# Graph layer with top-k filter: last 512 rows finished in two halves, the overflow flag made between them, the branch put ahead of the wait for stores

**Profiler page.** How to read it: one execution, slowest core, us unless ns; L and a number is a source line. 1 busy time by engine, 2 the same in 40 slices (tenths; PEclk the granted TensorE clock), 3 DMA queues, 4 the chain that set the end, 5 groups by cost and what they waited for, 6 DMA issues and landing times.

```text
span 1021.1 us, 9126 instructions
## 1 busy us (share of the span) xinstructions
PE 1001.5 (98%) x3311; PEld 441.4 (43%) x3311; DVE 931.0 (91%) x459; ACT 926.1 (91%) x481; POOL 807.4 (79%) x1075
## 2 busy tenths in 40 slices
PE   9999999999999999999999999999999999999995
PEld 6543444444444444444444444444444444444442
DVE  0899999999999989899998999999899999989992
ACT  6799989989898998989899898999989899899993
POOL 6497989888997988798797888888789788878301
PEclk9999999999999999999999999999999999999998
DMA  9988988989898988989888897988889798888501
GB/s 316 348 288 289 319 298 283 306 271 318 264 311 290 296 290 279 311 260 309 291 280 280 289 320 243 312 294 279 282 284 316 248 314 294 280 293 293 199 1 32
DMA packets 167711, 282.57 MB, mean 277 GB/s; under 512 B 83056, under 2 KB 100080, under 8 KB 167664
## 3 DMA queue, kind: packets, MB, share of 16 engines
q0 software_dynamic: 147456, 269.03, 78.8%
q1 hardware_dynamic: 19632, 12.73, 4.1%
q10 hardware_dynamic: 576, 0.20, 0.1%
HBM read 277.17 MB, written 4.19 MB: 276 GB/s over the span
## 4 chain that ended last, share of the span: by engine, by line
PE 85%; DVE 7%; issue 3%; DMA 2%; ACT 2%; POOL 1%; SPq 0%; POOLq 0%
PE acc L560 78%; PE work L545 6%; DVE a_tiles L330 3%; DVE t_tiles L339 3%; DMA a_tiles<-in_adj 1%; ACT t_tiles L421 1%; POOL a_tiles L654 1%; PE acc L568 1%; DMA g_sb<-in_x 1%; DVE a_tiles L332 0%; ACT a_tiles L399 0%; DVE stats L309 0%; DVE y_sb L304 0%; SPq L258 0%; DVE o_sb L373 0%
## 5 line engine op out<-in xcount | busy, mean ns | idle before, releaser
L560 PE MATMUL acc<-t_tiles,g_sb 128*128 128x512 f32 x2048 | 896.2, 595 | 5.2 <-ACT t_tiles L421 5.1
L654 POOL DMA_DIRECT2D a_tiles<-in_adj x1024 | 748.4, 739 | 154.3 <-PE work L545 88.6
L560 PEld LDWEIGHTS acc<-t_tiles,g_sb 128*128 128x128 f32 x2048 | 383.7, 190 | 493.3 <-issue 483.1
L339 DVE STREAM_TRANSPOSE t_tiles<-a_tiles 128x4096 f32<-128x4096 f32 x128 | 568.1, 4439 | 30.0 <-ACT a_tiles L399 28.9
L421 ACT ACTIVATE t_tiles<-t_tiles 128x4096 f32<-128x4096 f32 x128 | 461.8, 3608 | 61.6 <-DVE t_tiles L339 61.0
L399 ACT ACTIVATE a_tiles<-a_tiles 128x4096 f32<-128x4096 f32 x104 | 375.1, 3606 | 0.0
L332 DVE TENSOR_SCALAR a_tiles<-a_tiles 128x4096 f32<-128x4096 f32 x104 | 234.6, 2256 | 0.0
L330 DVE SCALAR_TENSOR_TENSOR a_tiles<-a_tiles 128x4096 f32<-128x4096 f32 x24 | 105.2, 4385 | 28.3 <-DMA a_tiles<-in_adj 28.3
L545 PE MATMUL work<-a_tiles,fold_bf 128*32 128x512 bf16 x960 | 65.4, 390 | 1.3 <-issue 1.3
L632 POOL TENSOR_TENSOR o_sb<-y_sb,mean 128x512 f32<-128x512 f32 x15 | 27.1, 1804 | 39.1 <-DVE var_eps L324 38.8
L545 PEld LDWEIGHTS work<-a_tiles,fold_bf 128*32 128x32 bf16 x960 | 19.8, 94 | 53.0 <-issue 37.8
(11 more groups left out here) (51 smaller groups left out, 122.6 us busy)
## 6 DMA issues: line engine op xcount, KB each, us to landing
a_tiles<-in_adj POOLq DMA_DIRECT2D x1024, 256.0 KB, 4.8
x_sb<-in_x SPq DMA_DIRECT2D x16, 256.0 KB, 2.9
out_dram<-o_sb SPq DMA_DIRECT2D x16, 256.0 KB, 3.3
g_sb<-in_x SPq DMA_DIRECT2D x3, 1024.0 KB, 10.3
g_sb<-in_x SPq DMA_DIRECT2D x4, 256.0 KB, 4.1
eye_sb<-in_eye ACTq DMA_DIRECT2D x1, 64.0 KB, 3.4
wp_sb<-in_L_gnn_W_proj ACTq DMA_DIRECT2D x1, 64.0 KB, 3.7
wg_sb<-in_L_gnn_W_gcn ACTq DMA_DIRECT2D x1, 64.0 KB, 5.9
```

Source lines behind the costliest of these rows:

```text
L339: V.transpose(t_tiles[:, k % T_RING, :].rearrange("p (b i r) -> p i b r", i=STRIPS, r=32), a_chunk(k).rearrange("p i (b r) -> p i b r", r= ...
L560: ins = T.matmul(acc[:, g % 2, :], g_sb[:, c, b, :], t_tiles[:, k % T_RING, b * GROUP:(b + 1) * GROUP], start=(c == 0 and b == 0), stop=(c ...
L654: pool.dma_start(a_tiles[32 * q + j:32 * q + 32:4, n % A_RING, :, :], strips[j::4, :, at:at + RUN]).then_inc(a_loaded[n % A_RING], 16)
```

**Starting point.**

| what | before |
|---|---|
| time, median of 3 runs | 1023.24 us |
| profiled execution: its time, and its span in the trace | 1022.84 us, 1021.1 us |
| busy: PE, DVE, ACT, POOL | 98%, 91%, 91%, 79% |
| L332, cut at zero on DVE, one chunk | 2256 ns |
| L399, square on ACT, one chunk | 3606 ns |
| L560, PE, one of the two passes of a 128 x 512 product | 595 ns (they overlap: 48 in 21.03 us) |
| L568, PE, one of the four transpositions back | 4 in 0.66 us at the end |
| granted clock of PE over the span | 0.997 |

**Reference program.**

```python
sim = jnp.tanh(adj * adj)
filt = sim * (adj > 0)
vals, idx = jax.lax.top_k(filt, 350)          # of each row
new_adj = zeros.at[rows, idx].set(where(keep, vals, 0.0))
h2 = jnp.tanh(x @ W_proj + b_proj)
feat = jax.nn.relu(new_adj @ (h2 @ W_gcn) + b_gcn)
out = _layernorm(x + feat, axis=-1)
```

**Change tried.** The last group's products go into two accumulators of 256 columns each. The last chunk is taken for the first half, then, behind the two small products of the bounds, for the second half, with the first half's transposition back and the turn of the bounds in the middle. Relu, addition of `x`, statistics, power, scaling and store of the last group are made by halves. The flag is computed ahead of the second half's addition. The engines wait for the final stores inside or behind the branch instead of ahead of it. In the last group, the fourth chunk's square moves from DVE to ACT (DVE keeps the cut), and ACT counts a chunk in two pieces, 4 and 12 strips, instead of four of 4. Two constants are loaded late into a free slot of `t_tiles`, and the weights share memory with `junk`.

```diff
+FEW = STRIPS // TILES
+HALF = GROUP // 2
...
+        last_acc = (acc[:, (GROUPS - 1) % 2, 0:HALF], work[:, 5, 0:HALF])
...
-        on_vector = [k % ON_VECTOR == 0 or k < HEAD or LAST <= k < ALL - 1 for k in range(ALL)]
+        on_vector = [k % ON_VECTOR == 0 or k < HEAD or LAST <= k < ALL - 1 and k % 4 != 3 for k in range(ALL)]
...
+                if g == GROUPS - 1:
+                    sp.wait_ge(used, T_RING + ALL - 3)
+                    for dst, src in ((same_row_sb, same_row), (same_fold_sb, same_fold)):
+                        sp.dma_start(dst, src).then_inc(same_loaded, 16)
...
-            sp.wait_ge(o_ready, GROUPS)
-            sp.dma_start(out_rows[0], o_sb[:, :].rearrange("p (t d) -> p t d", t=TILES)).then_inc(o_stored, 16)
+            for half in range(2):
+                sp.wait_ge(o_ready, GROUPS + half)
+                tiles = slice(2 * half, 2 * half + 2)
+                sp.dma_start(out_rows[0, :, tiles, :], o_sb[:, half * HALF:(half + 1) * HALF]
+                             .rearrange("p (t d) -> p t d", t=2)).then_inc(o_stored, 16)
...
+            def add_half(half):
+                dve.wait_ge(feat_turned, GROUPS + 1 + half)
+                cols = slice(half * HALF, (half + 1) * HALF)
+                V.tensor_tensor(y_sb[:, cols], work[:, 2 + half, cols], x_sb[:, cols], ALU.add).then_inc(y_ready, 1)
+                dve.wait_ge(y_ready, GROUPS + 2 + half)
+                for t in range(2 * half, 2 * half + 2):
+                    V.bn_stats(stats[:, t, :], y_sb[:, t * D:(t + 1) * D]).then_inc(stats_ready, 1)
+                moments(stats_ready, STEPS + 6 * half + 2, slice(2 * half, 2 * half + 2), mv_ready)
+
+            def scale_half(half):
+                dve.wait_ge(norm_step, 2 * GROUPS - 1 + half)
+                for t in range(2 * half, 2 * half + 2):
+                    ins = V.tensor_scalar(o_sb[:, t * D:(t + 1) * D], y_sb[:, t * D:(t + 1) * D], mean[:, t:t + 1],
+                                          rstd[:, t:t + 1], ALU.subtract, ALU.mult)
+                ins.then_inc(o_ready, 1)
...
             V.tensor_reduce(bound_max[:, :], bound[:, :], AX.X, ALU.max).then_inc(bound_step, 1)
-
-            finish(GROUPS - 1)
-            dve.wait_ge(norm_step, 2 * GROUPS - 1)
-            dve.wait_ge(o_stored, 16 * (GROUPS - 1))
-            for t in range(TILES):
-                ins = V.tensor_scalar(o_sb[:, t * D:(t + 1) * D], y_sb[:, t * D:(t + 1) * D], mean[:, t:t + 1],
-                                      rstd[:, t:t + 1], ALU.subtract, ALU.mult)
-            ins.then_inc(o_ready, 1)
+            add_half(0)
             dve.wait_ge(bound_turned, 1)
             V.tensor_reduce(bound_all[:, :], work[0:1, 0, 0:D], AX.X, ALU.max).then_inc(bound_step, 1)
             dve.wait_ge(bound_step, 4)
             V.tensor_scalar(over_i[:, :], bound_all[:, :], TOP + 0.5, None, ALU.is_gt).then_inc(flag_ready, 1)
+            add_half(1)
+            dve.wait_ge(o_stored, 16 * (GROUPS - 1))
+            scale_half(0)
+            scale_half(1)
 
             dve.wait_ge(flag_ready, 1)
             over = dve.value_load(over_i[0:1, 0:1])
-            dve.wait_ge(o_ready, GROUPS)
             with dve.If(over > 0):
+                dve.wait_ge(o_ready, GROUPS + 1)
                 exact_rows(dve, V, moments)
...
-                many = STRIPS // TILES
-                for t in range(TILES):
-                    if c * TILES + t >= 2:
-                        act.wait_ge(a_counted, c * TILES + t - 1)
-                    S.activation(junk[:, t % 2], a_chunk(k)[:, t * many:(t + 1) * many, :], ACT.Sign,
-                                 accum_out=a_count[:, c, t:t + 1]).then_inc(a_counted, 1)
+                for part, strips in enumerate((slice(0, FEW), slice(FEW, STRIPS))):
+                    if c + part >= 1:
+                        act.wait_ge(a_counted, 2 * c + part)
+                    S.activation(junk[:, 0:strips.stop - strips.start, :], a_chunk(k)[:, strips, :], ACT.Sign,
+                                 accum_out=a_count[:, c, part:part + 1]).then_inc(a_counted, 1)
...
-            relu(GROUPS - 1)
+            act.wait_ge(feat_turned, GROUPS)
+            for half in range(2):
+                act.wait_ge(used, T_RING + ALL + half)
+                cols = slice(half * HALF, (half + 1) * HALF)
+                S.activation(feat[:, cols], last_acc[half], ACT.Relu, bias=bg_sb[:, :])\
+                    .then_inc(feat_ready, 1)
 
             act.wait_ge(flag_ready, 1)
             over = act.value_load(over_i[0:1, 0:1])
-            act.wait_ge(o_stored, 16 * GROUPS)
             out_tiles = out.rearrange("(t p) d -> t p d", p=D)
             with act.If(over > 0):
+                act.wait_ge(o_stored, 16 * (GROUPS + 1))
...
+            act.wait_ge(o_stored, 16 * (GROUPS + 1))
...
+            for k in range(ALL - LEAD, ALL - 1):
+                multiply_last_group(k)
+            multiply_half(ALL - 1, 0, 0, BLOCKS)
             pe.wait_ge(f_counted, 4 + COUNTS)
-            pe.wait_ge(a_counted, TILES * CHUNKS)
-            T.matmul(work[:, 4, 0:CHUNKS * TILES], same_row_sb[:, :], a_count[:, :, :].rearrange("p c t -> p (c t)"),
+            pe.wait_ge(a_counted, 2 * CHUNKS)
+            pe.wait_ge(same_loaded, 32)
+            T.matmul(work[:, 4, 0:CHUNKS * 2], same_row_sb, a_count[:, :, :].rearrange("p c t -> p (c t)"),
                      start=True, stop=True).then_inc(bound_mm, 1)
-            T.matmul(work[:, 5, 0:COUNTS], same_fold_sb[:, :], f_count[:, :], start=True, stop=True).then_inc(bound_mm, 1)
-            turn_back(GROUPS - 1)
+            T.matmul(work[:, 4, D:D + COUNTS], same_fold_sb, f_count[:, :], start=True, stop=True).then_inc(bound_mm, 1)
+            multiply_half(ALL - 1, 1, 0, BLOCKS // 2)
+            turn_back_half(0)
             pe.wait_ge(bound_step, 3)
             T.transpose(work[0:1, 0, 0:D], bound_max[:, :], eye_sb[:, :]).then_inc(bound_turned, 1)
+            multiply_half(ALL - 1, 1, BLOCKS // 2, BLOCKS)
+            turn_back_half(1)
...
-            pool.wait_ge(mv_ready, GROUPS)
-            G.tensor_tensor(rstd[:, :], var_eps[:, :], minus_half[:, :], ALU.pow).then_inc(norm_step, 1)
-            pool.wait_ge(o_stored, 16 * GROUPS)
+            for half in range(2):
+                tiles = slice(2 * half, 2 * half + 2)
+                pool.wait_ge(mv_ready, GROUPS + half)
+                G.tensor_tensor(rstd[:, tiles], var_eps[:, tiles], minus_half[:, tiles], ALU.pow).then_inc(norm_step, 1)
 
             pool.wait_ge(flag_ready, 1)
             over = pool.value_load(over_i[0:1, 0:1])
             with pool.If(over > 0):
+                pool.wait_ge(o_stored, 16 * (GROUPS + 1))
```

More of the change, by code:

```diff
@@ L64, in build @@
         g_sb = sb("g_sb", [D, CHUNKS, BLOCKS, D])
-        junk = sb("junk", [D, 2, STRIPS // TILES, QUARTER], BF16)
+        junk_sb = sb("junk", [D, (STRIPS - FEW) * QUARTER // 2])
+        junk = junk_sb[:, :].bitcast(BF16).rearrange("p (i n) -> p i n", n=QUARTER)
         x_sb = sb("x_sb", [D, GROUP])
@@ L70, in build @@
         eye_sb = sb("eye_sb", [D, D])
-        same_row_sb = sb("same_row_sb", [D, D])
-        same_fold_sb = sb("same_fold_sb", [D, D])
         fold_sb = sb("fold_sb", [D, FOLDS])
         fold_bf = sb("fold_bf", [D, FOLDS], BF16)
-        wp_sb = sb("wp_sb", [D, D])
-        wg_sb = sb("wg_sb", [D, D])
         bp_sb = sb("bp_sb", [D, 1])
@@ L85, in build @@
         minus_half = sb("minus_half", [D, TILES])
-        a_count = sb("a_count", [D, CHUNKS, TILES])
+        a_count = sb("a_count", [D, CHUNKS, 2])
         f_count = sb("f_count", [D, COUNTS])
-        bound = sb("bound", [D, TILES + GROUPS - 1])
+        bound = sb("bound", [D, 2 + GROUPS - 1])
         bound_max = sb("bound_max", [D, 1])
@@ L94, in build @@
         x_all = g_sb[:, :, :, :].rearrange("p (w u) b d -> p w (u b) d", u=2)
+        wp_sb = junk_sb[:, 0:D]
+        wg_sb = junk_sb[:, D:2 * D]
         x_t = (feat, y_sb, o_sb, x_sb)
+        same_row_sb, same_fold_sb = t_tiles[:, 0, 0:D], t_tiles[:, 0, D:2 * D]
         h2_t = t_tiles[:, T_RING - 1, :].rearrange("p (s m q r) -> p s m q r", s=2, q=4, r=32)
@@ L112, in build @@
         consts_loaded = sem("consts_loaded")
+        same_loaded = sem("same_loaded")
         x_first_loaded = [sem(f"x_first_loaded{q}") for q in range(4)]
@@ L250, in exact_rows @@
                 V.bn_stats(stats[:, 0, :], y_sb[:, 0:D]).then_inc(e_step, 1)
-                moments(e_step, at + 7, 1, e_mv)
+                moments(e_step, at + 7, slice(0, 1), e_mv)
         @block.sync
@@ L263, in _ @@
                     .then_inc(x_wide_loaded[w - 1], 16)
-            for dst, src in ((bg_sb[:, :], b_gcn.rearrange("(d a) -> d a", a=1)), (fold_sb[:, :], fold),
-                             (same_row_sb[:, :], same_row), (same_fold_sb[:, :], same_fold)):
+            for dst, src in ((bg_sb[:, :], b_gcn.rearrange("(d a) -> d a", a=1)), (fold_sb[:, :], fold)):
```

(85 more changed lines are left out.)

**Predicted.** It took ACT to become the last group's limit, and ACT and GpSimd branching after the store wait to set the end. Gains of 1.1 plus about 2, so 3.0 us, gave 1020.2 us, range 1018.2 to 1022.8.

**After the run.** The edit hardly moved the run time (-0.41%).

The changed kernel takes 1020.26 us (median of six runs, 1018.53 to 1020.65) beside 1023.99 us for the kernel before in the same comparison. The ratio is 0.9959, 95% interval 0.9948 to 0.9970: it is faster by 0.3 to 0.5%, about 3.7 us by the medians. The profiled execution took 1020.30 us and its span is 1018.5 us, against 1021.1 us before.

What follows compares the result with a forecast made beforehand.

Steps and rivals of the forecast that it cites:

- Branching ahead of the wait for the store shortens the end: At the kernel's end, ACT's and GpSimd's branches overlap the work, sparing 1 to 3 us; GpSimd's second power limits this.
- The sign by which it was recognised: Instruction fetches at 1017.5 and 1020.6 us, after the store's last data, read as ACT and GpSimd branching after the store wait.
- Moving one square from VectorE to ScalarE nets nothing: Last group: spares DVE 2.1 us, gives ACT 3.6 us; ACT becomes the limit, PE's last wait ends within 1 us of before.
- Work added ahead of the last product's end, 1.0 us: Bounds' products, first half's transpositions and bounds' turn ahead of PE's end: about 0.8 us, plus 0.2 for twice the passes.
- From the last product to the scaled rows, 1.7 us shorter by halves: Behind the last product: halved relu, addition, statistics and scaling save 1.5 us, transpositions 0.2; moments and power keep their length.
- The half store lands 0.4 us sooner: Final store: being half as large, it saves some 0.4 us beyond its issue about 0.7 us earlier.
- The strongest way to the other side: Fetches belong to engines following the flag or end of work; only about 1 us won, ACT's square returns it: 1023.0 us.

**Why the forecast time came out, with several of its steps wrong.**

**The main cause.** Before, GpSimd waited for the final store ahead of its branch. The store's last packet ended at 1017.09 us; GpSimd then read the flag, branched, spent 2.68 us in its last record (a DRAIN) ahead of the closing barrier, and was ready at 1020.83 us, the last of all engines. The run ended 0.24 us later, 3.98 us behind the store's last packet. Now GpSimd does this beside the store and is ready at 1016.48 us. ScalarE comes last, at 1018.29 us, because it waits for the store behind its branch, and the end lies only 0.86 us behind the store's last packet. That takes 3.1 us off. The last rows are scaled 1.9 us sooner behind TensorE's last product, the store lands 1.3 us later behind them, and the last product itself ended 0.2 us later counted from the last group's start. The sum is -3.6 us, and the medians show -3.7 us. With GpSimd's wait alone put back ahead of its branch the changed kernel took 1022.94 us instead of 1020.26 us.

**Branching ahead of the wait for the store shortens the end: right, its size low, its limit wrong.** The prediction counted about 2 us (1 to 3) for it, with GpSimd's second power as the limit. From the store's last packet to the end it was 3.1 us, and putting GpSimd's wait back cost 2.7 us. The limit is not GpSimd, which was ready 1.8 us ahead of ScalarE, but ScalarE's wait for the store. And the gain doesn't come without the rest: the old kernel with only the waits moved took 1023.3 us beside 1023.9 us, no change clear of noise. There the flag came last, 0.36 us behind the scaling, and TensorE, which branches on it too, was ready only 4.5 us behind the flag; in the old kernel as it was, TensorE had been ready just 0.9 us ahead of GpSimd. The early flag alone gave nothing either (1024.5 us beside 1023.9 us), since GpSimd still waited for the store. Each wait hid behind the other, and the gain of 3.7 us needs both out of the way.

**The sign by which it was recognised: wrong.** The prediction took instruction fetches at 1017.5 and 1020.6 us, behind the store's last data, for ScalarE and GpSimd branching. They follow the flag, and the first falls inside TensorE's branch. With the flag made at 1013.66 us instead of 1015.47 us in the old kernel, the first came at 1015.24 us instead of 1017.48 us and the second at 1018.78 us instead of 1020.55 us, and the end did not come sooner; with GpSimd's wait put back, the last 4.6 us of the span hold no fetch at all. ScalarE's wait isn't needed for the loss either: GpSimd's alone gave it, 1022.94 us against 1023.1 us with all put back. The Trainium skill, "Runtime: NRT & Kernel Launch", section Instruction fetch mechanics, says that a taken branch to a page outside the window forces a fetch of that page before the engine goes on; the traces agree for TensorE, whose branch took 3.4 to 3.9 us with a fetch of 16 KB inside it, 1.6 to 2.3 us behind the flag (2.0 us in the old kernel, 1.6 us with its flag early, 1.8 us in the changed kernel). That such a fetch exists did not mean that it lay on the path that ended last.

**Moving one square from VectorE to ScalarE nets nothing: wrong by 0.7 us.** ScalarE did become the limit, as expected: it had no idle time between 950.6 and 996.2 us. But TensorE's waits in the last group fell from one of 1.51 us to two of 0.27 and 0.26 us. With the square back on VectorE the wait was 1.47 us again, the last product ended 0.7 us later, and the kernel took 1021.05 us (an interval that overlaps the changed kernel's). The step failed because it set VectorE's 2.1 us off against ScalarE's 3.6 us; ScalarE's idle time of 0.7 us in each of several chunks, which it named, took up part of the added square.

**Work added ahead of the last product's end, 1.0 us: about right.** With the square on VectorE, so that only the halves differ, the last product ended 58.69 us behind the start of the group's products, against 57.86 us before: 0.8 us.

**From the last product to the scaled rows, 1.7 us shorter by halves: right.** It went from 6.25 to 4.32 us, 1.9 us.

**The half store lands 0.4 us sooner: wrong, and it cost time.** From the last scaling to the store's last packet it took 1.98 us before and 3.24 us after. ScalarE's wait for this store ends last, so the 1.3 us are in the measured time. A 16 KB instruction fetch ran from 1015.55 to 1016.95 us in the middle of the store, and the store's remaining packets moved one by one from 1016.94 us on. In the changed kernel with the flag made last, where the fetches came only behind the store, it took 1.49 us. From this an estimate: with the store landing as quickly there, ScalarE would have been ready at about 1016.4 us, as early as GpSimd, and the end would come about 1.8 us sooner. No run tried this with the early flag kept.

The forecast was a gain of 3.0 us from 1023.24 us, to 1020.2 us (its terms add up to 3.1). Measured were 1020.26 us, but from 1023.99 us: a gain of 3.7 us, by the interval of the ratio 3.1 to 5.3 us. That the time itself came within 0.1 us is luck: in the profiles the branch gave 1.1 us more than forecast, the square 0.7 us, the halves 0.4 us, and the store 1.7 us less, and the median of the kernel before had moved by 0.75 us. The strongest way to the other side, 1023.0 us, had the first half of its condition met (the fetches do follow the flag) without its consequence, since GpSimd's cost needs no fetch to show.

**What to carry to other kernels.**

A run-time branch at the end of a kernel has a price on each engine, and not the same one: here the run ended 3.6 us behind GpSimd's last wait, TensorE was ready 4.2 to 4.7 us behind the flag, and ScalarE and SyncE were through it in under 1 us. Let each engine reach it as early as it can, and put waits that protect only the rare path inside it. Write down for each engine when it is ready at the closing barrier, and what released it last (flag, store, its own work); moving one of them buys only the distance to the next, so that two changes that each give nothing can give 3.7 us together, here with the halves and the moved square. Don't take the activity that stands next to the end, or an equal distance in two kernels, for its cause: look which engine comes last, move what releases it, and see whether the end follows.

**What the runs showed of the hardware that was not expected.**

- GpSimd's DRAIN ahead of the closing barrier took 2.68 us in six of the eight kernels, and 2.78 and 2.79 us in the two where it began 0.1 us ahead of the end of GpSimd's last operation; the other engines' took 0.01 to 0.08 us. It is most of the 3.6 us from the end of GpSimd's wait to the end of the run. Reading the flag took each engine 0.46 to 0.55 us. The branch record took 0.04 to 0.07 us on GpSimd, ScalarE, VectorE and SyncE, and 3.4 to 3.9 us on TensorE. The Trainium skill, "Advanced Engine Details and Errata", section Control Flow Timing, puts a compare-and-branch at about 108 ns. The four engines lie below that figure and TensorE, with its fetch, far above it; the measured times decide.
- In the changed kernel the store's packets thinned out: most moved by 1016.3 us, and 17 more came one at a time from 1016.94 to 1017.65 us, ten of them at 54 to 85 ns each instead of 27. The 16 KB fetch of queue 8 ran from 1015.55 to 1016.95 us. With the square on VectorE the next packet came at 1017.62 us and the fetch ended at 1017.63 us, and with GpSimd's wait put back they were 1016.50 and 1016.52 us. That the fetch held the DMA engine of these packets is likely from the times, as the packets went on within 0.02 us of its end in all three, but was not tried by itself.
- TensorE's granted clock fell to the lower level (mean 0.81 from 42.4 to 51.2 us) behind a wait of 2.4 us at the first product in the profiled executions of the changed kernel and of four others, and stayed at 1.00 behind such a wait in three, the kernel before among them. The same program parts did both; the last group's start lay 0.6 to 1.3 us later where it fell.
- A product of 256 columns with its own weight load took 0.216 us per pass, from one start to the next, against 0.429 us for 512 columns: halving the width cost TensorE almost nothing.
